# A graph layer on one core: 109 sorted chunks in five classes in place of 94, and steps of one chunk with one group of sorted columns

## The chip, the cores and the metric

One core of one Trainium2 chip runs the whole program in one launch. The metric is the device time of that launch in microseconds; three executions of the kernel before gave 2406.23 to 2417.98 us, with a median of 2410.16. Each execution's profile also gives the span of the instructions and the clock that was granted to TensorE.

## The reference, cut to what matters

Two graph layers over the same 200,000 edges and 6,250 nodes with 128 features. The edges arrive sorted by destination; the sources are random. Destinations are dense at low node numbers (a number is 6250 times the square of a uniform draw), so an early chunk of edges reaches few nodes. The first layer averages edge features by destination, the second is the one that the change is in:

```python
h = relu(ln(x @ W1 + b1, g1, bt1))
row, col = edge_index            # sources, destinations (sorted)
h_src = h[row]
ef = concatenate([h_src, h[col]], axis=1)
w = sigmoid(relu(ef @ We1 + be1) @ We2 + be2)[:, 0]
aggr = segment_sum(w[:, None] * h_src, col, num_segments=n)
gate = sigmoid(concatenate([h, aggr], axis=-1) @ Wg + bg)
out = ln(gate * aggr + (1.0 - gate) * h, g2, bt2)
```

So every edge needs two rows of its source (the row of `h @ We1_src`, and the row of `h`), one row of its destination (`h @ We1_dst + be1`), a dot product of 128 with `We2` behind a relu, a sigmoid, and a weighted addition into its destination's column.

## The kernel before, in words

The program is written out for five engines with explicit semaphores. `done(name)` is a semaphore that the producer of `name` raises by one, `need(eng, name, n)` makes an engine wait for item n of it, and `run_stages(n, [(delay, f), ...])` (near the end of the file) writes out a software pipeline: in iteration t each `f` is called for step t minus its delay, in the order of the list.

A **chunk** is 512 edges, 128 lanes (partitions) by J = 4; there are 391. The first edge loop (layer one) takes pairs of chunks from a ring that SyncE fills, ends at about 385 us, and beside it the later sorting is prepared: GpSimd, VectorE and TensorE rank the edges of the first 94 chunks (`rank_in`, `rank_totals`, `rank_pick`, lines 880 to 910; `scan` and `before_` on VectorE). A stretch of node work follows, which writes two tables to HBM: `src_table` with a node's two source rows, 1 KB together, and `dst_table` with the destination rows in three bf16 parts.

The second edge loop treats two kinds of chunks.

**Gathered chunks**, 297 of them. GpSimd issues four indirect DMAs a chunk (line 969), 128 rows of 1 KB each, into one of ten slots; the slots of a pair are free once the weighted sums of the pair five steps back are made (line 962). A step is two chunks (`pair_chunks`), so there are 149 steps, and the engines do, for step q:

- VectorE, iteration q: `hot_t` makes the one-hot of destinations (line 1949); iteration q + 2: `logits`, the relu and dot of the 8 lane groups of both chunks in one pair of operations over 1024 elements (`edge_dots`, lines 562 and 564); iteration q + 3: `weigh_`, 8 small operations (line 568) that place each weight in a 40-wide window; iteration q + 5: `acc2` adds each chunk's window to the sums (line 577).
- TensorE, iteration q + 1: `hidden_mm` (destination parts, line 550) and, last in the iteration, `hidden_sum` (adds the gathered source part, line 556); iteration q + 4: `wsum` (weighted sums, line 573).
- ScalarE: `edge_weight` (sigmoid, line 1179).
- SyncE loads the destination windows (line 814) and the relative rows (line 752).

**Sorted chunks**, the first 94, in four classes of 39, 19, 19 and 17 chunks. Their edges are not gathered. They are placed in cells by source block (a block is 128 nodes, there are 49): a class has `cap` columns of 128 cells in each block, four in the first class and two in the others. A class is sorted with one-hots (`sort_rows` on VectorE, line 1909; `sort_columns` on ScalarE, lines 1188 and 1191; `sort_mm` on TensorE, line 1434), ten tokens (lane groups) a step in the first class and three in the others. Then a **rider** (a group of four columns: one block of the first class, two blocks of the others) rides on a step of gathered chunks. For a rider, ScalarE makes one-hots of sources and destinations (`cell_hots`, lines 1207 and 1209; `place_sources`, lines 1217 and 1220), TensorE picks the source and destination rows with 8 matmuls (16 records, as each float32 matmul makes two) into a bank of its own (`rider_mm`, lines 1455 and 1456), VectorE makes their dots, 512 elements wide, in a pair of operations of its own inside `logits`, and places the weights (`cell_weigh`, line 1959); TensorE sums them by node (`cell_sums_mm`, line 1477), ScalarE moves the sums (`sums_out`, line 1198), and TensorE folds them with the block's `h` two steps later (`fold`, line 1485). SyncE loads each rider's blocks and columns (lines 784, 786 and 794). There are 49 + 3 x 25 = 124 riders; the first rides on step 23, and from there each step has one.

SyncE's order in the loop is fixed by hand: chunk by chunk, with the riders' loads put in at steps counted from the rider's own.

## Time and profile before

| | us |
|---|---|
| median of three executions | 2410.16 |
| lowest, highest | 2406.23, 2417.98 |
| the profiled execution | 2417.22 |
| its span, first to last instruction | 2415.5 |
| mean granted clock of TensorE, share of 2.4 GHz | 0.795 |

| engine | busy us | share |
|---|---|---|
| TensorE (PE) | 1871.6 | 77% |
| VectorE (DVE) | 1675.7 | 69% |
| GpSimd (POOL) | 1404.9 | 58% |
| ScalarE (ACT) | 1100.8 | 46% |

PE, PEld (its weight loads), DVE, ACT, POOL and SP are the engines' names in the rows. A row of a timeline has the start and the duration in us, engine, line, operation, what is written and read, shapes and a count where like instructions are merged, and in brackets the engine's idle time before it and what ended that: "issue" means that the profile shows nothing that the engine waited for, "remote" a semaphore whose writer could not be named. A row of a table of stretches has the busy us of each engine with its instructions, then the granted clock (1.00 is 2.4 GHz, 0.50 is 1.2 GHz), the busy share of the DMA engines and the GB/s.

### The profile page before, as it was taken

How to read it: one execution, taken by the hardware profiler on the slowest of the kernel's cores; microseconds unless marked ns; L12 is line 12 of the kernel's file. 1: busy time of each engine (PE TensorE's matmuls, PEld its weight loads, DVE VectorE, ACT ScalarE, POOL GpSimd, SP SyncE). 2: the span in 40 equal slices, each digit the busy share in tenths (PEclk: the TensorE clock that was granted, in tenths of full speed). 3: DMA queues.
4: the chain of work that ended last, by engine and by line, in shares of the span. 5: the costliest groups of instructions: out<-in, count | busy, mean ns of one | idle time of the engine just before them, and what ended most of it. 6: DMA issues, size and time to landing. Idle time of an engine off the chain costs nothing.

```text
span 2415.5 us, 44754 instructions
## 1 busy us (share of the span) xinstructions
PE 1871.6 (77%) x14694; PEld 1751.2 (72%) x14695; DVE 1675.7 (69%) x4900; ACT 1100.8 (46%) x2658; POOL 1404.9 (58%) x1430
## 2 busy tenths in 40 slices
PE   4999986737876778787887788888788887888880
PEld 3787875536776778787877788887788877778760
DVE  7788877749865667766676676766676656666666
ACT  2566646635511444444444444454444433444325
POOL 4555304855666666566656666665666666666635
PEclk9999996968766777777777777777777777777785
DMA  7899990453434445455454545554555555555511
GB/s 277 291 329 330 341 306 13 160 149 103 120 111 133 137 136 151 139 148 150 140 142 138 150 150 165 152 149 145 150 162 157 163 149 160 158 163 154 149 32 53
DMA packets 278514, 392.87 MB, mean 163 GB/s; under 512 B 74753, under 2 KB 178436, under 8 KB 278155
## 3 DMA queue, kind: packets, MB, share of 16 engines
q1 hardware_dynamic: 218783, 230.00, 30.0%
q0 software_dynamic: 57024, 155.79, 22.3%
q10 hardware_dynamic: 2476, 4.22, 0.5%
q8 instruction: 119, 1.95, 0.3%
q14 instruction: 112, 0.92, 0.1%
HBM read 374.69 MB, written 15.12 MB: 161 GB/s over the span
## 4 chain that ended last, share of the span: by engine, by line
PE 67%; issue 17%; POOL 6%; DVE 6%; another core or an unknown queue 2%; ACT 1%; DVEq 1%; DMA 0%; SPq 0%; ACTq 0%; POOLq 0%
PE psum L573 13%; PE psum L556 12%; PE psum L1455 9%; PE psum L1456 9%; PE psum L521 8%; PE psum L1477 5%; POOL x_rows L969 4%; PE psum L550 2%; PE psum L1342 2%; PE psum L1485 2%; PE psum L1434 1%; PE psum L1372 1%; DVE stats L1821 1%; POOL ring L969 1%
## 5 line engine op out<-in xcount | busy, mean ns | idle before, releaser
L969 POOL DMA_INDIRECT x_rows<-src_table,lane_src x720 | 690.3, 959 | 429.6 <-issue 193.3
L562 DVE SCALAR_TENSOR_TENSOR psum<-psum,we_all 128x1024 f32<-128x1024 f32 (+1 forms) x273 | 272.6, 999 | 374.7 <-remote 317.9
L1179 ACT ACTIVATE weight<-logit,be_all 128x12 f32<-128x12 f32 (+2 forms) x149 | 45.2, 303 | 751.5 <-DVE logit L564 513.9
L573 PE MATMUL psum<-weighted,x_rows 128*128 128x40 f32 x1440 | 226.2, 292 | 153.4 <-issue 150.4
L1455 PE MATMUL psum<-ring,sums 128*128 128x128 f32 x980 | 315.3, 419 | 36.1 <-issue 35.8
L573 PEld LDWEIGHTS psum<-weighted,x_rows 128*128 128x128 f32 x1440 | 211.7, 214 | 153.3 <-issue 152.4
L577 DVE TENSOR_TENSOR sums<-sums,psum 128x128 f32 (+4 forms) x812 | 201.1, 248 | 173.9 <-issue 110.8
L1456 PE MATMUL psum<-ring,sums 128*128 128x128 f32 x980 | 303.1, 409 | 16.1 <-issue 15.8
L969 POOL DMA_INDIRECT late_gathers<-src_table,lane_src x232 | 222.7, 960 | 139.7 <-issue 61.9
L969 POOL DMA_INDIRECT ring<-src_table,lane_src x236 | 225.6, 956 | 130.0 <-issue 63.7
L1455 PEld LDWEIGHTS psum<-ring,sums 128*128 128x128 f32 x980 | 256.3, 316 | 50.1 <-issue 50.1
L564 DVE TENSOR_REDUCE logit<-psum 128x8 f32<-128x1024 f32 (+1 forms) x273 | 266.9, 978 | 20.5 <-issue 0.4
L1456 PEld LDWEIGHTS psum<-ring,sums 128*128 128x128 f32 x980 | 257.6, 320 | 22.2 <-issue 22.2
L568 DVE TENSOR_SCALAR weighted<-iota,lane_dst,weight 128x40 f32<-128x40 f32 x1188 | 271.8, 326 | 0.0
L556 PE MATMUL psum<-x_rows,ident 128*128 128x128 f32 x1440 | 232.3, 324 | 14.7 <-issue 13.2
L521 PE MATMUL psum<-ring 128*64 128x128 f32 x3128 | 220.1, 284 | 26.0 <-issue 21.0
L556 PEld LDWEIGHTS psum<-x_rows,ident 128*128 128x128 f32 x1440 | 225.3, 244 | 19.0 <-issue 19.0
L521 PEld LDWEIGHTS psum<-ring 128*64 128x64 f32 x3128 | 172.9, 139 | 50.5 <-issue 31.6
L1207 ACT ACTIVATE sums<-ring,sums 128x1024 f32<-128x1024 bf16 (+1 forms) x124 | 141.2, 1138 | 110.1 <-PE psum L1456 85.3
L1217 ACT ACTIVATE sums<-sums 128x128 f32<-128x128 f32 x490 | 155.5, 395 | 0.0
L1909 DVE TENSOR_SCALAR sums<-sums,src_low 128x128 bf16<-128x128 bf16 x376 | 124.2, 335 | 33.1 <-remote 30.0
L1209 ACT ACTIVATE sums<-sums,ones 128x1024 f32<-128x1024 f32 (+1 forms) x124 | 141.3, 1139 | 9.1 <-issue 0.7
(266 smaller groups left out, 3439.9 us busy)
## 6 DMA issues: line engine op xcount, KB each, us to landing
ring<-in_edge_attr SPq DMA_DIRECT2D x195, 512.0 KB, 5.5
ring<-rel_table SPq DMA_DIRECT2D x74, 512.0 KB
ring<-cell_table SPq DMA_DIRECT2D x121, 256.0 KB
ring<-src_table SPq DMA_DIRECT2D x144, 128.0 KB
x_rows<-src_table,lane_src POOLq DMA_INDIRECT x720
ring<-dst_table SPq DMA_DIRECT2D x297, 32.0 KB
ring<-src_table SPq DMA_DIRECT2D x104, 64.0 KB
src_table<-ring SPq DMA_DIRECT2D x12, 512.0 KB, 2.9
```

The lines of the kernel that those rows point to most:

```text
L521: last = eng.matmul(out, hot[:, j, :], v[:, j, :], start=(j == 0), stop=(j == J - 1), skip_group_check=True)
L556: last = eng.matmul(out[:, j, :], ident[:, :], rows_[:, j, 0:P], start=False, stop=True, skip_group_check=True)
L562: eng.scalar_tensor_tensor(hid, hid, 0.0, wide["we2"][:, :].unsqueeze(1).to_broadcast([P, n, P]), ALU.max, ALU.mult)
L564: return eng.tensor_reduce(out, hid, AX.X, ALU.add)
L568: last = eng.tensor_scalar(out[:, j, :], iota1[:, 0:W], dst[:, j:j + 1], wt[:, j:j + 1], ALU.is_equal, ALU.mult)
L573: last = eng.matmul(out, rows_[:, j, P:2 * P], hot[:, j, :], start=(j == 0), stop=(j == J - 1))
L577: return eng.tensor_tensor(table[..., bass.ds(start, width)], table[..., bass.ds(start, width)], part, ALU.add)
L969: eng.indirect_dma_start(gathered(c)[:, j, :], None, src_table, bass.IndirectOffsetOnAxis(ap=lane_src[:, t:t + 1], axis=0)).then_inc(gathe ...
L1209: eng.activation(hots, hots, ACT.Relu, bias=ones[:, 0:1], scale=-1.0).then_inc(done("cell_hot"), 1)
L1217: eng.activation(place_src[:, u % 2, i, :], iota_s, ACT.Abs, bias=cell[:, 0, at_ + i:at_ + i + 1], scale=-1.0)
L1455: eng.matmul(o, node_hot[:, u % 2, 0, e], src_part[:, u % U_SLOTS, col_block(u, i), :], start=True, stop=False, skip_group_check=True)
L1456: last = eng.matmul(o, node_hot[:, u % 2, 1, e], base_dst[:, k % 2, :], start=False, stop=True, skip_group_check=True)
```

## The change

The sorted chunks go from 94 to 109, in five classes of 41, 19, 19, 16 and 14; the spans of nodes that a class may reach go from 64, 80, 112, 128 to 80, 96, 128, 128, 128. A step now has a list of chunks: a step with a rider takes one chunk, a step without one takes two. On a rider step the rider's four columns stand in the second of the step's two banks, where the second chunk would be, so one pair of dots operations and one sigmoid serve chunk and rider. The riders are spread evenly over the steps, so that steps of two chunks lie between. The gathers' slots are counted by chunks, with a semaphore for each slot; GpSimd waits, every second chunk, for the weighted sum of the step whose chunk had the slot. SyncE's loads in the loop are put in a list with the step at which each may go, and sorted by it. Tokens sorted a step go from 10 and 3 to 9 and 2. Some buffers move, and the ranking covers 436 tokens without padding.

```diff
-CLASSES = ((0, 39, 4), (39, 19, 2), (58, 19, 2), (77, 17, 2))
-SPANS = (64, 80, 112, P)
-SORTED = 94
+CLASSES = ((0, 41, 4), (41, 19, 2), (60, 19, 2), (79, 16, 2), (95, 14, 2))
+SPANS = (80, 96, P, P, P)
+SORTED = 109
...
-        SORT_STEPS = [10] + [3] * (n_classes - 1)
+        SORT_STEPS = [9] + [2] * (n_classes - 1)
...
+        later_chunks = n_gather - 2 * RIDE_AT
+        n_steps = RIDE_AT + n_riders + -(-(later_chunks - n_riders) // 2)
...
+        step_chunks, step_of = [], []
+        for q in range(n_steps):
+            some = range(len(step_of), min(len(step_of) + (1 if q in riders else 2), n_gather))
+            step_chunks.append(some)
+            step_of += [q] * len(some)
...
-        gather_in = [[sem(f"s_gather_in{i}_{j}") for j in range(2)] for i in range(G_SLOTS // 2)]
+        gather_in = [sem(f"s_gather_in{i}") for i in range(G_SLOTS)]
...
+        def hidden(q, k):
+            return bank[2 * (q % 2) + k].rearrange("p (j f) -> p j f", j=J)
...
-        cell_hidden = bank[5][:, :].rearrange("p (k f) -> p k f", k=COLS)
+        def step_rows(q):
+            return len(step_chunks[q]) * J + (rider_cols(riders[q]) if q in riders else 0)
...
+            loads = []
+            for b in range(-(-n_gather // Q_BATCH)):
+                c = b * Q_BATCH
+                loads.append((step_of[c - Q_SLOTS + Q_BATCH - 1] + 1.0 if c >= Q_SLOTS else -1.0, len(loads), windows_load, b))
+            for k in range(R_SLOTS, -(-n_gather // R_BATCH)):
+                loads.append((step_of[(k - R_SLOTS + 1) * R_BATCH - 1], len(loads), rel_reload, k))
+            for k in range(n_classes):
+                freed = ride(last_rider[k - 2]) + 1.0 if k >= 2 else 0.0
+                cells_time = max(CELLS_OUT[k] + 0.5, freed)
+                loads.append((cells_time, len(loads), cells_out, k))
+                for u in range(first_rider[k], last_rider[k] + 1):
+                    rider_time = max(cells_time, ride(u - U_SLOTS) + 1.2 if u >= U_SLOTS else 0.0)
+                    loads.append((rider_time, len(loads), rider_load, u))
+                    loads.append((max(rider_time, ride(u - U_SLOTS) + FOLD_LAG + 4.3 if u >= U_SLOTS else 0.0), len(loads), h_load, u))
+            for _, _, load_, item in sorted(loads, key=lambda x: x[0:2]):
+                load_(item)
...
             for c in range(n_gather):
-                if c % 2 == 0:
-                    need(eng, "wsum", c // 2 - G_SLOTS // 2)
+                if c % 2 == 0 and c >= G_SLOTS:
+                    need(eng, "wsum", step_of[min(c + 1, n_gather - 1) - G_SLOTS])
...
             def rider_mm(q):
-                need(eng, "cell_logit", u - 1)
...
-                    o = cell_hidden[:, i, :]
+                    o = hidden(q, 1)[:, i, :]
...
             def hidden_sum(q):
-                for j in range(2):
-                    eng.wait_ge(gather_in[q % (G_SLOTS // 2)][j], 32 * sum(len(pair_chunks(i)) for i in range(q % (G_SLOTS // 2), q + 1, G_SLOTS // 2)))
-                for c in pair_chunks(q):
-                    last = add_src_part(eng, hidden(c), gathered(c))
+                for k, c in enumerate(step_chunks[q]):
+                    eng.wait_ge(gather_in[c % G_SLOTS], 16 * J * (c // G_SLOTS + 1))
+                    last = add_src_part(eng, hidden(q, k), gathered(c))
...
             def logits(q):
                 if q in riders:
-                    u = riders[q]
-                    need(eng, "weight", q - 4)
-                    need(eng, "rider_hidden", u)
-                    edge_dots(eng, logit[:, q % 4, 2, 0:rider_cols(u)], cell_hidden[:, 0:rider_cols(u), :]).then_inc(done("cell_logit"), 1)
+                    need(eng, "rider_hidden", riders[q])
                 need(eng, "hidden_sum", q)
-                n = len(pair_chunks(q))
                 need(eng, "weight", q - 4)
-                edge_dots(eng, logit[:, q % 4, 0:n, :].rearrange("p c j -> p (c j)"), hidden_pair(q)).then_inc(done("logit"), 1)
+                edge_dots(eng, logit[:, q % 4, :, :].rearrange("p c j -> p (c j)")[:, 0:step_rows(q)], hidden_step(q)).then_inc(done("logit"), 1)
```

The other functions of the loop (`hot_t`, `hidden_mm`, `wsum`, `weigh_`, `acc2`, `edge_weight`) change in the same manner, from the two chunks of a pair to `step_chunks[q]`.

## Rows read from the trace of the kernel before

**Rows 1.** The page's engine totals, and its chain by engine.
```profile
PE 1871.6 (77%) x14694; PEld 1751.2 (72%) x14695; DVE 1675.7 (69%) x4900; ACT 1100.8 (46%) x2658; POOL 1404.9 (58%) x1430
PE 67%; issue 17%; POOL 6%; DVE 6%; another core or an unknown queue 2%; ACT 1%; DVEq 1%; DMA 0%; SPq 0%; ACTq 0%; POOLq 0%
```
**Rows 2.** One source line, L969: some gathers (ns, first and last start), POOL's idle time before.
```profile
L969 POOL DMA_INDIRECT ring<-src_table,lane_src x236: 943/949/1387, 505.5 to 2308.6; - x118
...
  PE psum L573: 283.3, 100
  remote: 85.6, 40
```
**Rows 3.** Timeline of POOL: first gathers of bursts 17, 23, 26, 108, 138; burst 138's second, last.
```profile
698.50 0.95 POOL L969 DMA_INDIRECT x_rows<-src_table,lane_src  x1 [2.06 <-remote]
...
767.02 0.95 POOL L969 DMA_INDIRECT ring<-src_table,lane_src  x1 [0.30 <-issue]
...
804.13 0.95 POOL L969 DMA_INDIRECT x_rows<-src_table,lane_src  x1 [4.24 <-PE psum L573]
...
1824.40 1.26 POOL L969 DMA_INDIRECT ring<-src_table,lane_src  x1 [1.98 <-remote]
...
2185.13 0.97 POOL L969 DMA_INDIRECT ring<-src_table,lane_src  x1 [2.14 <-remote]
2186.40 0.95 POOL L969 DMA_INDIRECT ring<-src_table,lane_src  x1 [0.30 <-issue]
...
2193.92 0.95 POOL L969 DMA_INDIRECT ring<-src_table,lane_src  x1 [0.30 <-issue]
```
**Rows 4.** Table of stretches: PE, PEld, DVE, ACT, POOL busy; clock, DMA share, GB/s.
```profile
121.00:242.00 121.00, 114.74 (x1626) 96.20 (x1622) 98.23 (x220) 76.29 (x271) 65.37 (x57) 1.00 0.95 329
...
725.00:785.00 60.00, 38.44 (x213) 36.06 (x212) 30.78 (x88) 10.01 (x21) 39.92 (x43) 0.61 0.47 132
906.00:1027.00 121.00, 96.90 (x671) 95.12 (x671) 87.33 (x251) 57.28 (x124) 73.94 (x78) 0.78 0.50 145
2114.00:2234.00 120.00, 99.20 (x685) 96.00 (x684) 75.88 (x196) 50.41 (x105) 76.88 (x82) 0.78 0.54 159
1253.90:1258.80 4.90, 3.54 (x36) 3.57 (x35) 4.47 (x16) 2.51 (x6) 3.68 (x5) 1.00 0.77 187
1259.50:1265.80 6.30, 5.28 (x25) 5.11 (x25) 5.82 (x17) 2.42 (x8) 2.84 (x3) 0.50 0.47 152
```
**Rows 5.** Timeline of PE in a step with a rider; weighted sums of a later step.
```profile
1261.88 0.78 PE L1455 MATMUL psum<-ring,sums 128*128 128x128 f32 x2
...
1265.43 2.37 PE L556 MATMUL psum<-x_rows,ident 128*128 128x128 f32 x16
...
1267.97 0.61 PE L550 MATMUL psum<-ring,onehot_t 120*128 120x128 bf16 x8
...
1268.64 1.06 PE L1477 MATMUL psum<-sums 128*128 128x64 f32 x8
...
1271.56 0.20 PE L573 MATMUL psum<-weighted,late_gathers 128*128 128x40 f32 x1 [1.11 <-issue]
...
2180.27 1.88 PE L573 MATMUL psum<-weighted,ring 128*128 128x40 f32 x16
```
**Rows 6.** Timeline of DVE in the same step with a rider.
```profile
1262.74 0.20 DVE L577 TENSOR_TENSOR sums<-sums,psum 128x40 f32 x1 [0.15 <-issue]
...
1264.72 1.10 DVE L1959 TENSOR_SCALAR ring<-sums,weight 128x64 f32<-128x64 f32 x4
1265.68 1.77 DVE L568 TENSOR_SCALAR weighted<-iota,lane_dst,weight 128x40 f32<-128x40 f32 x8
1267.36 0.68 DVE L562 SCALAR_TENSOR_TENSOR psum<-psum,we_all 128x512 f32<-128x512 f32 x1
1268.12 0.69 DVE L564 TENSOR_REDUCE logit<-psum 128x4 f32<-128x512 f32 x1
1272.32 1.23 DVE L562 SCALAR_TENSOR_TENSOR psum<-psum,we_all 128x1024 f32<-128x1024 f32 x1 [3.51 <-remote]
```

More of the change, by code:

```diff
@@ L63, in gnn_pair @@
     CAP0 = CLASSES[0][2]
[L65 to L70 removed]
+    class_first = [first * J for first, _, _ in CLASSES]
+    class_end = [(first + n) * J for first, n, _ in CLASSES]
+    rank_tokens = tokens
+    assert class_first == [0] + class_end[:-1] and class_end[-1] == tokens and tokens < 2048
+    assert all(cap == CLASSES[1][2] for _, _, cap in CLASSES[1:])
     n_couples = -(-n_blocks // 2)
@@ L306, in gnn_pair @@
         spent_i = [a.bitcast(I32) for a in spent]
-        iota_s = yard(P)
+        iota_s = x_rows_flat[:, full_blocks * P:(full_blocks + 1) * P]
+        assert full_blocks < n_blocks and own_slots * SLOT <= full_blocks * P
         iota_col = yard(2)
@@ L815, in _, with windows_load @@
-            for q in range(n_steps, n_steps + 6):
-                if q in rider_loads:
-                    rider_load(rider_loads[q])
-                if q in h_loads:
-                    h_load(h_loads[q])
+            regs = None
+            def windows_load(b):
+                nonlocal regs
+                for c in range(b * Q_BATCH, min((b + 1) * Q_BATCH, n_gather)):
+                    if c % REGS == 0:
+                        regs = load_starts(start3_row, SORTED + c, SP)
+                    if c == b * Q_BATCH and c >= Q_SLOTS:
+                        need(eng, "hidden", step_of[c - Q_SLOTS + Q_BATCH - 1])
+                    eng.dma_start(window[:, c % Q_SLOTS, :], dst_table[bass.ds(regs[c % REGS], WIN_ROWS), :]).then_inc(window_batch(c)[0], 16)
@@ L887, in rank_totals @@
                 need(eng, "hot", scan_at(i, n - 1))
-                eng.tensor_copy(ends[:, some, 1:n_classes + 1], running[:, i % 2, 0:n, rank_tokens0 - 1:rank_tokens:rank_span])
+                for k, end in enumerate(class_end):
+                    eng.tensor_copy(ends[:, some, k + 1:k + 2], running[:, i % 2, 0:n, end - 1:end])
                 eng.drain()
@@ L1723, in ranked @@
                     eng.drain()
-                    for first, end, cap in ((0, rank_tokens0, CAP0), (rank_tokens0, tokens, CLASSES[1][2])):
+                    for first, end, cap in ((0, class_end[0], CAP0), (class_end[0], tokens, CLASSES[1][2])):
                         eng.scalar_tensor_tensor(pos[:, first:end], spent[1][:, first:end], float(cap * P), spent[3][:, first:end], ALU.mult, ALU.add)
@@ L1979, in weigh_ @@
                     cell_weigh(riders[q], q)
-                for k in range(len(pair_chunks(q))):
-                    last = weigh(eng, weighted[:, q % 3, k, :, :], lane_dst[:, c + k, :], weight[:, q % 4, k, :])
+                for k, c in enumerate(step_chunks[q]):
+                    last = weigh(eng, weighted[:, q % 3, k, :, :], lane_dst[:, SORTED + c, :], weight[:, q % 4, k, :])
                 last.then_inc(done("weigh"), 1)
@@ L1997, in acc2 @@
                     add_window(eng, aggr, base, n, folded_out(q)[:, 0:n])
-                for c in pair_chunks(q):
+                for k, c in enumerate(step_chunks[q]):
+                    if k and c % REGS == 0:
+                        regs = load_starts(start_row, SORTED + c, DVE)
                     eng.drain()
-                    last = add_window(eng, aggr, regs[c % REGS], W, window_out(c))
+                    last = add_window(eng, aggr, regs[c % REGS], W, window_out(q, k))
                 last.then_inc(done("acc2"), 1)
```

116 lines of the change are left out of this document (42 added, 74 removed).

## The prediction

> **What bounds the kernel now.** I read the page's engine totals and its chain first [rows 1]: PE is busy for 77% of the span and makes 67% of the chain, 17% of the chain is "issue" (nothing in the profile releases it). That points at PE, so I asked next what sets the pace of the second edge loop, which runs from about 474 us to 2309 us [rows 2]. Its GpSimd queue issues four gathers a chunk, 1188 in all for 297 chunks, and the pace is read from their start times [rows 3]. A gather is issued every 1.25 us (2185.13, 2186.40, last of the eight 2193.92), so a pair of chunks costs POOL 8 x 1.25 = 10.0 us, and then POOL waits some 2.1 us for a weighted sum. Those waits come to 283.3 + 85.6 us over the loop [rows 2]. With 8 gathers a burst, the period of a pair follows: burst 17 starts at 698.50, burst 23 at 767.02: 11.42 us, where steps have no sorted columns yet; burst 26 at 804.13, burst 108 at 1824.40: 12.44 us, with columns and sorting; burst 138 at 2185.13: 12.02 us, with columns, without sorting.
>
> The stage table [rows 4] gives what PE did in those periods. Without columns: 38.44 of 60 us, so 7.3 us busy and 4.1 idle in a period of 11.42. Columns without sorting: 99.20 of 120, so 9.9 busy and 2.1 idle of 12.02. Columns with sorting: 96.90 of 121, so 10.0 busy and 2.5 idle of 12.44. So 2.6 us more PE work lengthened the period by only 0.6 us: the rest was taken from PE's idle time. A step is paced by the burst of gathers and the answer to it, and PE's idle time is what is left over, not a cost of its own. The step in close-up [rows 5] shows that idle time in the middle of the weighted sums (1.11 us before a lone matmul, by "issue"); DVE waits beside it for 3.51 us [rows 6]. What PE is short of there, the rows do not show.
>
> **The change, part by part.** Sizes follow from the code. Sorted chunks go from 94 to 109, so gathered ones from 297 to 282: 7.5 pairs fewer. Column groups ("riders") go from 49 + 3 x 25 = 124 to 49 + 4 x 25 = 149. Steps go from 149 to 26 + 149 + 41 = 216: 26 of two chunks before the first rider, then 190 steps with 231 chunks, 149 of one chunk and a rider and 41 of two chunks. Before, 23 steps had no rider. Per pair of chunks in the rider stretch there are now 149/115.5 = 1.29 rider steps and 0.355 steps of two chunks, where one step was.
>
> POOL: 10.0 us a pair, as before. Its wait is now on the step of the chunk ten places back; ten chunks used to be five steps and are 10 x 190/231 = 8.2 steps. A slot is held for about four steps (sources added one iteration after the step's number, weighted sum four after), so gathers may run some five chunks ahead where it was two.
>
> PE, at the mixture of clocks seen: one chunk costs half of 2.37 (sources), half of 0.61 (destinations), half of 1.88 (weighted sum): 2.4 us. A rider costs 3.55 us (1261.88 to 1265.43) and 1.06 for its sums [rows 5]. From 9.95 a rider step of one chunk is 7.55, a two-chunk step without a rider 5.35, and a pair costs 1.29 x 7.55 + 0.355 x 5.35 = 11.6 us, against 9.95. This is the price of the change: a column holds fewer edges than a gathered lane group, since 14 chunks (56 columns) become 25 x 4 = 98.
>
> DVE: 87.33 of 121 is 9.0 us a period with sorting, 75.88 of 120 is 7.6 without [rows 4], so three sorted tokens cost 1.4. One chunk fewer saves half of 1.77 (weighting), 0.35 (window, with its gap) and some 0.2; the shared dots save the narrow pair, 1267.36 to 1268.81, 1.45 us [rows 6]. So a rider step is 7.6 - 1.45 - 1.45 = 4.7, with two tokens 5.6; a two-chunk step 7.6 - 1.45 - 1.1 (placing columns) - 0.3 = 4.8. Some 135 of the 190 steps sort, so the pair costs 1.29 x 5.4 + 0.355 x 5.4 = 8.9 us. ACT: 5.9 with sorting, 5.0 without [rows 4]; its work belongs to the rider, so 1.29 x 5.5 + 0.3 = 7.4. Both fit in 12 us, hidden behind gathers and PE; if that cover went they would set 9 us a pair, no loss.
>
> SP is given a sorted list of loads. Per pair it issues 1.29 groups of three rider loads where it issued one, the same windows and reloads; what it is late for would be the next rider's sources. I take 0: in the rows read here POOL waits for weighted sums, DVE and PE for nothing that SP loads. If SP were late, the step would wait for the landing, which is rival C's side of the range.
>
> The ranking in the first stage handles 436 tokens in place of 384 and five classes. POOL is busy 65.37 of 121 us there, DVE 98.23, and the DMA share is 0.95 [rows 4]: edge loads set that stage, and 13% more ranking stays under them; uncovered it would be at most 13% of POOL's 65 us a window, some 25 us over the stage. I take 0. One sorting start is longer by 60 tokens on a dozen small DVE operations: 1 us. Three extra steps before the first rider have the period they had.
>
> **The sum.** Bursts 0 to 25 keep their time. From burst 26 (804.13) to the last gather (2308.6, [rows 2]) the loop took 1506 us for 122.5 pairs, 12.3 each. Afterwards it is 115 pairs of U. Bounds for U: not under POOL's 10.0; not over PE's 11.6 plus today's 2.5 us idle, 14.1. The nearest rows are the three periods: 2.6 us of PE work cost 0.6 us, so 1.65 us more costs 0.4, and U = 12.3 + 0.4 = 12.7 if nothing else changes; the longer lead of the gathers speaks for less, down to 12.3. I take 12.5. 115 x 12.5 = 1437, a gain of 69 us, less 1: 2417.2 - 68 = 2349 for the profiled execution. That one stands 7 us above the median of the three runs, 2410.2, so the forecast is **2342 us**. In general the time is 905 + 115 U, and U = 13.1 is break-even.
>
> **A rule beside the rows.** PE ran at full clock until its idle stretch (granted clock 1.00 from 1253.9 to 1258.8) and at half after it (0.50 from 1259.5 to 1265.8) [rows 4], and the rider's matmuls fall in the half. My 11.6 us keeps that mixture; with the rider's matmuls at full clock, half of 3.55, the pair is 11.6 - 1.29 x 1.8 = 9.3 us. The Trainium skill ("TensorE: Matmul & The Clock Gate", section "HAM oscillation — how this bites in real kernels") says that waits between bursts of matmuls put PE back to the slow clock in each iteration, and that a restructured loop without the waits stays warm. The trace agrees as far as the fall goes; whether shorter steps avoid it no run here shows.
>
> **Rivals.** A, the forecast: gathers still pace the pairs, and PE's idle time absorbs most of the new work. For it: the period moved 0.6 us for 2.6 us of PE work. Against it: only 2.1 to 2.5 us of cover are left, and 1.65 of them are spent. Its own range is U = 12.0 to 12.9: 2285 to 2388.
>
> B, the lead of the gathers frees PE: POOL no longer waits each burst, the idle time goes and with it the half clock; PE 9.3, POOL 10.0 and DVE 8.9 then run nearly side by side, U = 10.7, 2135 us. For it: slots were the only thing that POOL waited for. Against it: in the steps without riders PE had 4 us to spare and the period was still 11.42.
>
> C, slower: PE's idle time is not cover but a fixed cost of its own, per burst, and the half clock stays. Then U = 11.6 + 2.1 to 2.5, 13.9: 2503 us. It decides from U = 13.1, that is when more than 1.5 us of idle a pair remains. For it: PE is the busiest engine and "issue" 17% of its chain. Against it: the idle time halved when riders began.
>
> D, the two cancel: U between 13.0 and 13.2. That the change would not do what it says is no case of its own: the counts follow from the code, unless a class overflowed its cells or its span. The fullest class has 430 edges a block for 512 places, and the fifth spans some 117 nodes of 128; I give it one in a hundred, inside C.
>
> **Chances.** A 0.48, B 0.13, D 0.12, C 0.27. Half a per cent, 12 us, is about what a measurement of this kernel tells from no change. So faster 0.61, same 0.12, slower 0.27. The range reaches into B and C until about one in ten is left out at either end: 2210 to 2465 us (U 11.35 to 13.55); A alone would be 2285 to 2388.
>
> **What would show it.** In the new profile: 1128 gathers; bursts of eight still about 12.5 us apart after burst 26, POOL waiting about 2 us in each; PE busy about 11.6 us of each pair with under 1 us idle. B shows as bursts 10 to 11 us apart, and a mean granted clock well above 0.78. C shows as idle "issue" time of 2 us a pair beside a PE busy for 11.6. One dots operation of 1024 in place of 512 and 1024 a rider step, DVE near 8.9 us a pair. The prediction is wrong if pairs are over 13.1 us apart, or if another engine than PE or POOL (SP's late loads, ACT's chain of column work) ends the waits.

## The result, and the profile after

The changed kernel takes 2569.4 us (median of ten executions, 2547.41 to 2580.34) beside 2412.8 us for the kernel before: a ratio of 1.062, 95% interval 1.058 to 1.066, slower by 157 us where 68 us faster was forecast. Its profiled execution took 2565.6 us. The experiments were run in five sets, each beside the kernel before, which took 2414 and 2424 us in two of them and 2527 to 2534 us in the other three (2533 and 2424 us on one and the same chip), with no trace of it there, so times are compared within a set, and where they are not, the text says so.

The same views as in the numbered rows of the kernel before follow for the changed kernel. The page's engine totals and chain [rows 1]:

```profile
PE 1959.9 (76%) x15150; PEld 1789.6 (70%) x15151; DVE 1748.6 (68%) x5038; ACT 1257.5 (49%) x3071; POOL 1362.5 (53%) x1415
...
PE 69%; issue 18%; DVE 6%; another core or an unknown queue 2%; ACT 2%; DVEq 1%; SPq 1%; DMA 0%; ACTq 0%; POOL 0%; POOLq 0%
```

The bound has the same name as before, and "issue" is still 18% of the chain. The gather line (now line 983; 565, 559, 582, 1464, 1465 and 1486 were 556, 550, 573, 1455, 1456 and 1477), by count, first and last start, and what ended GpSimd's waits [rows 2]:

```profile
L983 POOL DMA_INDIRECT x_rows<-src_table,lane_src x680: 940/946/1737, 488.0 to 2450.2; - x170
L983 POOL DMA_INDIRECT ring<-src_table,lane_src x224: 940/946/1240, 519.3 to 2421.6; - x112
L983 POOL DMA_INDIRECT late_gathers<-src_table,lane_src x224: 940/946/1132, 540.5 to 2435.6; - x112
...
  PE psum L582: 453.4, 75
  issue: 303.4, 996
  remote: 119.4, 55
```

There are 1128 gathers, as counted, but GpSimd waits 453.4 us for weighted sums and 119.4 us for a semaphore without a name where it waited 283.3 and 85.6: it no longer sets the pace. GpSimd's timeline [rows 3], burst 26 first, one burst with the wait behind it, and burst 108:

```profile
825.98 0.94 POOL L983 DMA_INDIRECT x_rows<-src_table,lane_src  x1 [3.38 <-remote]
...
1060.24 0.94 POOL L983 DMA_INDIRECT ring<-src_table,lane_src  x1 [2.27 <-PE psum L582]
1061.49 0.95 POOL L983 DMA_INDIRECT ring<-src_table,lane_src  x1 [0.30 <-issue]
...
1069.00 0.94 POOL L983 DMA_INDIRECT ring<-src_table,lane_src  x1 [0.30 <-issue]
1076.84 0.94 POOL L983 DMA_INDIRECT late_gathers<-src_table,lane_src  x1 [6.90 <-PE psum L582]
...
1998.12 0.94 POOL L983 DMA_INDIRECT ring<-src_table,lane_src  x1 [5.16 <-PE psum L582]
```

From burst 26 to burst 108 the period is (1998.12 - 825.98) / 82 = 14.29 us, where it was 12.44. Eight gathers still take 10 us; what grew is the wait. Busy time by stage, with a close-up of one stall and of the 7 us behind it [rows 4]:

```profile
740.00:800.00 60.00, 39.85 (x252) 36.26 (x253) 30.99 (x77) 3.12 (x9) 38.71 (x40) 0.70 0.49 142
906.00:1027.00 121.00, 98.60 (x665) 93.20 (x665) 85.20 (x247) 66.94 (x150) 66.93 (x70) 0.81 0.46 135
2100.00:2220.00 120.00, 98.01 (x642) 91.63 (x642) 73.40 (x197) 54.10 (x121) 64.06 (x68) 0.78 0.50 145
...
1066.60:1072.00 5.40, 1.85 (x13) 1.56 (x12) 4.65 (x16) 0.52 (x3) 2.73 (x3) 1.00 0.49 165
1072.00:1079.00 7.00, 7.00 (x39) 6.99 (x38) 5.61 (x16) 6.73 (x17) 1.85 (x2) 0.53 0.28 83
```

PE's share of busy time, 98.60 of 121, is what it was (96.90); per pair that is now 11.6 us busy and 2.6 idle. In the close-up PE idles for 3.55 of 5.40 us, and then works without a break at a granted clock of 0.53. PE's timeline in that stretch [rows 5]:

```profile
1066.67 0.39 PE L1465 MATMUL psum<-ring,sums 128*128 128x128 f32 x2
1067.36 0.36 PE L565 MATMUL psum<-x_rows,ident 128*128 128x128 f32 x1 [0.31 <-issue]
1068.77 0.27 PE L565 MATMUL psum<-x_rows,ident 128*128 128x128 f32 x1 [1.04 <-issue]
1070.19 0.40 PE L565 MATMUL psum<-x_rows,ident 128*128 128x128 f32 x2 [1.16 <-issue]
1071.63 0.61 PE L565 MATMUL psum<-x_rows,ident 128*128 128x128 f32 x4 [1.04 <-issue]
1072.08 0.38 PE L1444 MATMUL psum<-sums 128*98 128x256 bf16 x2
1072.29 0.47 PE L559 MATMUL psum<-ring,onehot_t 120*128 120x128 bf16 x4
...
1073.01 1.85 PE L582 MATMUL psum<-weighted,late_gathers 128*128 128x40 f32 x8
```

Lone matmuls of one and the same chunk start 1.4 us apart, and the profile shows nothing that they waited for. VectorE works on beside them (4.65 of 5.40 us). Set beside GpSimd's rows: the row of gathers began at 1060.24; seven microseconds of matmuls ran without a gap; the first gap is behind the sixth gather; the last gather starts at 1069.00, and PE is free again at 1071.6. The kernel before has a gap of the same kind in [rows 5]. Such gaps are called the stall below.

### The profile page after: what moved, and what is told of

Read it like the earlier page. It is cut to its first block, busy times and chain, and to the rows that moved or that the text cites. A ratio compares the mean times of both kernels' runs of the same rounds, so it can differ in the third digit from the quotient of the medians.

```text
span 2563.8 us, 46451 instructions
## 1 busy us (share of the span) xinstructions
PE 1959.9 (76%) x15150; PEld 1789.6 (70%) x15151; DVE 1748.6 (68%) x5038; ACT 1257.5 (49%) x3071; POOL 1362.5 (53%) x1415
## 4 chain that ended last, share of the span: by engine, by line
PE 69%; issue 18%; DVE 6%; another core or an unknown queue 2%; ACT 2%; DVEq 1%; SPq 1%; DMA 0%; ACTq 0%; POOL 0%; POOLq 0%
PE psum L565 14%; PE psum L582 11%; PE psum L530 8%; PE psum L1464 7%; PE psum L1486 7%; PE psum L1465 7%; PE psum L559 4%; PE psum L1444 4%; PE psum L1494 3%; PE psum L1352 2%; PE psum L1382 1%; DVE stats L1826 1%; PE psum L538 1%; DVE ring L1838 1%
## 5 line engine op out<-in xcount | busy, mean ns | idle before, releaser
L983 POOL DMA_INDIRECT x_rows<-src_table,lane_src x680 | 649.6, 955 | 555.4 <-PE psum L582 292.7
L571 DVE SCALAR_TENSOR_TENSOR psum<-psum,we_all 128x1024 f32<-128x1024 f32 x216 | 264.9, 1227 | 432.4 <-remote 245.6
L586 DVE TENSOR_TENSOR sums<-sums,psum 128x128 f32 (+3 forms) x822 | 206.9, 252 | 172.3 <-issue 98.6
L1464 PE MATMUL psum<-ring,sums 128*128 128x128 f32 x1176 | 287.6, 328 | 38.7 <-issue 38.4
L1465 PE MATMUL psum<-ring,sums 128*128 128x128 f32 x1176 | 278.6, 318 | 45.2 <-issue 44.7
L573 DVE TENSOR_REDUCE logit<-psum 128x8 f32<-128x1024 f32 x216 | 263.0, 1217 | 17.4 <-issue 1.7
L1465 PEld LDWEIGHTS psum<-ring,sums 128*128 128x128 f32 x1176 | 220.7, 231 | 56.5 <-issue 56.3
L1189 ACT ACTIVATE weight<-logit,be_all 128x8 f32<-128x8 f32 x216 | 63.6, 295 | 372.5 <-DVE logit L573 193.5
L1464 PEld LDWEIGHTS psum<-ring,sums 128*128 128x128 f32 x1176 | 219.1, 230 | 35.9 <-issue 35.6
L1227 ACT ACTIVATE sums<-x_rows,sums 128x128 f32<-128x128 f32 x588 | 186.7, 393 | 98.6 <-remote 95.7
L559 PE MATMUL psum<-ring,onehot_t 120*128 120x128 bf16 x1128 | 134.0, 253 | 90.6 <-issue 77.0
L1217 ACT ACTIVATE sums<-ring,sums 128x1024 f32<-128x1024 bf16 (+1 forms) x149 | 167.7, 1126 | 40.2 <-PE psum L1465 24.7
```

The costliest lines, as they stand in the source:

```text
L559: last = eng.matmul(out[:, j, :], hot_t[:, j, :], win, start=(j == 0), stop=False, skip_group_check=True)
L571: eng.scalar_tensor_tensor(hid, hid, 0.0, wide["we2"][:, :].unsqueeze(1).to_broadcast([P, n, P]), ALU.max, ALU.mult)
L573: return eng.tensor_reduce(out, hid, AX.X, ALU.add)
L586: return eng.tensor_tensor(table[..., bass.ds(start, width)], table[..., bass.ds(start, width)], part, ALU.add)
L983: eng.indirect_dma_start(gathered(c)[:, j, :], None, src_table, bass.IndirectOffsetOnAxis(ap=lane_src[:, t:t + 1], axis=0)).then_inc(gathe ...
L1227: eng.activation(place_src[:, u % 2, i, :], iota_s, ACT.Abs, bias=cell[:, 0, at_ + i:at_ + i + 1], scale=-1.0)
```

## The experiments

Two tables worked out from the traces carry most of what follows. The first divides PE's time from the first destination matmul of the 61st gathered chunk to that of the 241st by 90 pairs; the clock is that of 900 to 1800 us.

```
run                                    pair   PE busy  idle   clock
before                                12.40   10.07    2.33   0.77
changed                               14.26   11.50    2.76   0.80
e1   before, source picks twice       13.84   11.56    2.28   0.75
e2   changed, 94 chunks, 4 classes    13.03   10.59    2.44   0.76
e3   changed, no source picks         13.63   10.82    2.81   0.73
e4   changed, one gather of four      10.40    9.23    1.18   0.94
e5   changed, rows of 64 bytes        14.62   11.66    2.97   0.79
e6   e4, plain loads for the rest     10.41    9.24    1.17   0.94
e7   changed, wait at every chunk     12.58   10.35    2.23   0.85
e10  e7 and a pause of 1.1 us         12.45   10.54    1.91   0.87
e12  before and a pause of 1.1 us     12.24   10.18    2.06   0.80
e15  e7 and a pause of 0.6 us         12.40   10.34    2.06   0.86
e16  changed and a pause of 1.1 us    12.37   10.39    1.97   0.88
```

The second sorts PE's gaps over 0.3 us between 870 and 2000 us by the place, in its row, of the last gather that had started when the gap began (a row: starts under 1.6 us apart). Each entry is the time at that place in us, behind the last gather of a row 2.6 us at most, and the gaps that began there as a share of it; a gap counts whole, also where it runs on into the next place (e7 has some rows of up to 12, left out here).

```
place in the row      1     2     3     4     5     6     7     8
before             124 0% 125 0% 123 0% 114 2% 122 8% 111 18% 105 48% 218 57%
changed             99 1%  99 2%  98 0%  98 7%  98 19% 98 35%  98 31% 203 61%
e5, short rows      97 3%  97 2%  97 0%  97 2%  97 14% 97 35%  97 37% 203 65%
e7, wait each      175 2% 171 1% 172 2% 287 9%  49 49% 49 55%  49 34%  96 72%
```

In the kernel before 204 of 206 us of such gaps begin behind the fifth gather of a row or later, and all of them end by "issue".

**e1: more PE work in the kernel before, nothing else.**

```diff
                 for i in range(rider_cols(u)):
                     o = cell_hidden[:, i, :]
+                    eng.matmul(o, node_hot[:, u % 2, 0, e], src_part[...], start=True, stop=True, ...)
                     eng.matmul(o, node_hot[:, u % 2, 0, e], src_part[...], start=True, stop=False, ...)
```

> The kernel before, with the four source picks of every rider made twice (the second overwrites the first), so PE has 4 float32 matmuls more a pair and nothing else changes. By the rows, half of 3.55 us, 1.8 us a pair at half clock, 0.9 us at full clock, on 124 pairs. If PE's idle time is cover, as the forecast had it (2.6 us of PE work cost 0.6 us of period), the pair goes from 12.3 to about 12.7 us and the time from 2410 to about 2460 us. If the idle time is a fixed part that no work can use (rival C), the pair goes to between 13.2 and 14.1 us and the time to between 2520 and 2630 us.

2602.7 us against 2413.9, ratio 1.079 (1.074 to 1.084). Pairs went up by 1.44 us for 1.49 us of busy time, and the idle time stayed (2.28 for 2.33). PE's idle time took in none of the work: rival C's reading, and the second expectation, in the kernel before itself.

**e2: the new steps with the old classes.**

```diff
-CLASSES = ((0, 41, 4), (41, 19, 2), (60, 19, 2), (79, 16, 2), (95, 14, 2))
-SPANS = (80, 96, P, P, P)
-SORTED = 109
+CLASSES = ((0, 39, 4), (39, 19, 2), (58, 19, 2), (77, 17, 2))
+SPANS = (64, 80, 112, P)
+SORTED = 94
```

> The changed kernel's steps (one chunk and a rider, or two chunks) with the four classes and 94 sorted chunks of before: 124 riders, 297 gathered chunks, 211 steps. If the loss lies in the number of columns, this is near the kernel before, 2410 us, or a little below it, and the first gather is back at 474 us. If the loss lies in the steps themselves (1.5 steps a pair in place of 1), pairs stay above 13.5 us and the time above 2540 us. If PE's busy time plus a fixed idle time sets the pair, it is 0.99 x 7.55 + 0.51 x 5.35 + 2.3 = 12.5 us, about 2430 us.

2535.8 us, ratio 1.052 (1.046 to 1.058): with the same gathers and riders as before, the new steps and what comes with them (9 and 2 tokens sorted a step, the order of the loads, the wait for the later of two steps) cost most of the loss. The third expectation, some 2430 us from busy time and a fixed idle time, was missed by 106 us. From the 61st to the 241st chunk pairs are 0.63 us longer than in the kernel before, 0.52 of it busy time; from the 241st to the 289th they rose to 13.8 us with 3.3 idle. That is more of the stall: between 1900 and 2400 us 112 of PE's 117 idle us end by "issue" in gaps over 0.3 us, and three rows of gathers run to 16. The first gather starts at 468.8 us, where the changed kernel has 488.0 and the kernel before 473.9: ranking 109 chunks in five classes costs some 19 us ahead of the loop.

**e3: less PE work in the changed kernel.**

```diff
-                    eng.matmul(o, node_hot[:, u % 2, 0, e], src_part[...], start=True, stop=False, ...)
-                    last = eng.matmul(o, node_hot[:, u % 2, 1, e], base_dst[...], start=False, stop=True, ...)
+                    last = eng.matmul(o, node_hot[:, u % 2, 1, e], base_dst[...], start=True, stop=True, ...)
```

> The changed kernel without the four source picks of each rider (it leaves out the source half of the sorted edges' hidden rows, so their weights are others). PE loses 1.29 x 1.8 = 2.3 us a pair at half clock, 1.2 us at full clock. If PE's busy time plus a fixed idle time sets the pair, it falls from 14.2 to between 11.9 and 13.0 us, and the time to between 2305 and 2430 us. If something else paces it (gathers, DVE, ScalarE), the pair falls by under 0.8 us and the time stays above 2475 us.

2496.4 us in one run. By its numbers that is the second expectation (pairs fell by 0.63 us, under 0.8), but not by its reason, that another engine paces the pair: PE's busy time itself fell by only 0.68 us where 1.2 to 2.3 were expected, and idle time stayed (2.81 for 2.76). So idle time is again no cover, but work taken out does not come back in full: the granted clock fell from 0.80 to 0.73, and the rest of the work took longer. Why it fell, no run shows.

**e4 to e6: what it is in the gathers.** e4 issues one of a chunk's four gathers from the 21st chunk on. e5 keeps all four and cuts each to 128 rows of 64 bytes. e6 is e4 with the other three lane groups loaded by SyncE in one plain DMA.

```diff
 e4
-                for j in range(J):
+                for j in range(J if c < 2 * G_SLOTS else 1):
 e5
+                        eng.indirect_dma_start(gathered(c)[:, j, 0:16], None, src_table.rearrange("n (a b) -> (n a) b", b=16), ...)
 e6
+                eng.dma_start(gathered(c)[:, 1:J, :], src_table[first:first + (J - 1) * P, :]...)
```

> The changed kernel with one gather of four from the 21st gathered chunk on (the other three lane groups of a slot keep older rows, so sums are others). PE, DVE and ScalarE do all that they did. If PE's idle stretches in the loop come with the gathers, they vanish: PE's busy share goes from 0.80 to over 0.95 and pairs come to 11.6 us or below, the time to 2270 us or below. If they belong to the steps (waits between engines), pairs stay between 13.5 and 14.2 us, the time over 2480 us.

> The changed kernel with all its gathers, but from the 21st gathered chunk on each fetches 128 rows of 64 bytes in place of 1 KB (so sources and sums are others). The number of indirect DMAs, GpSimd's time and every wait stay. If the bytes that the gathers move are what stalls PE, this is near the run with one gather of four: pairs about 10.4 us, under 2150 us. If it is the gathers as such (their issue and their descriptors, whatever they carry), pairs stay between 13 and 14.3 us, the time between 2430 and 2570 us.

> The changed kernel with one gather of four from the 21st gathered chunk on, and the other three lane groups of each slot loaded by SyncE with one plain DMA of 128 x 3 rows of 1 KB from fixed rows (so sources and sums are others). The bytes written to the slots are those of the changed kernel. If the bytes stall PE, pairs go back towards 14 us, the time over 2400 us. If it is GpSimd's indirect gathers, it stays near the run with one gather of four: pairs 10 to 11 us, under 2150 us.

e4 took 2042.1 us: 527 us, a fifth of the kernel, went with three quarters of the gathers. Its stages, columns as above:

```profile
906.00:1027.00 121.00, 105.98 (x913) 101.63 (x912) 110.62 (x324) 86.49 (x189) 22.76 (x24) 0.96 0.39 112
1300.00:1420.00 120.00, 106.36 (x923) 102.15 (x923) 110.03 (x325) 88.77 (x209) 21.64 (x23) 0.97 0.43 127
```

DVE is now the busiest engine, at over 91%, PE's share is 0.89 where over 0.95 was expected, and the clock is 0.96. The idle time did not vanish: 1.18 us a pair stayed, in part waits for DVE. Busy time fell from 11.5 to 9.23 us a pair with the same matmuls: 2.3 us of a pair went with the lower clock (0.80 for 0.94), 1.6 us were idle time. e6 took 2037.6 us, with these stages:

```profile
906.00:1027.00 121.00, 108.53 (x930) 105.05 (x929) 109.62 (x318) 87.02 (x193) 22.69 (x24) 0.94 0.64 188
1300.00:1420.00 120.00, 106.09 (x920) 101.58 (x917) 110.41 (x326) 88.12 (x209) 22.69 (x24) 0.97 0.68 205
```

The DMA engines move 188 and 205 GB/s in place of 112 and 127, so the plain loads bring 76 and 78 GB/s, about what the bytes of the gathers are in the changed kernel (135 - 63 = 72 GB/s, from e5), and pairs are the same to 0.01 us. e5, with half the bytes of the changed kernel (63 GB/s against 135 in the stretch from 906 us), took 2609.1 us, somewhat above its range, in a set where the kernel before took 2534, and keeps the stall place by place (second table). So it is not the bytes: it is GpSimd's indirect DMAs as such. Whether plain DMAs issued by GpSimd would do the same was not tried. The Trainium skill ("SBUF — State Buffer", section "SBUF: two separate sides") states that a DMA and a compute engine cannot slow each other at SBUF; for the bytes the two runs agree.

**e7 and e8: shorter rows of gathers.** e7 waits before every chunk for the step whose chunk had its slot. e8 keeps the wait of the changed kernel and puts three tiny writes behind each gather, and a drain behind each chunk.

```diff
 e7
-                if c % 2 == 0 and c >= G_SLOTS:
-                    need(eng, "wsum", step_of[min(c + 1, n_gather - 1) - G_SLOTS])
+                if c >= G_SLOTS:
+                    need(eng, "wsum", step_of[c - G_SLOTS])
 e8
+                    for i in range(3):
+                        eng.memset(spacer[:, 3 * j + i:3 * j + i + 1], 0)
+                eng.drain()
```

> The changed kernel with GpSimd waiting before every chunk for the weighted sum of the step whose chunk had its slot, in place of before every second chunk for the later of two. Bursts of eight gathers break into bursts of four. If PE's idle stretch belongs to the second half of a long burst, it shrinks: idle 1 us a pair in place of 2.7, the time 2350 to 2450 us. If each gather costs PE the same wherever it stands, pairs stay within 0.3 us of 14.2, the time between 2535 and 2590 us.

> The changed kernel with three tiny writes of GpSimd behind every gather, so that gathers start some 1.6 us apart in place of 1.25 (about 13 us a burst of eight, with the same total). If PE stalls because gathers come back to back, its idle time shrinks and its clock rises: pairs 12.5 to 13.5 us, paced by GpSimd, the time 2370 to 2490 us. If each gather costs PE the same, or if the length of the burst sets the stall, pairs go to 14.2 us or above, the time over 2560 us.

e7 took 2381.3 us, ratio 0.941 (0.935 to 0.947); its two repetitions (e9, e17) gave 0.942 and 0.941, at 2385.7 and 2377.9 us. Two lines changed, and the kernel is below the kernel before in all three sets (and below its 2413 us beside the changed kernel too); no set has it beside the changed kernel. The gain did not come as expected: idle time fell by 0.5 us a pair, to 2.23 and not to 1, busy time by 1.15, with a clock of 0.85 for 0.80. PE's timeline shows both conditions in one stretch:

```profile
1055.30 0.29 PE L1486 MATMUL psum<-place_dst,sums 128*128 128x80 f32 x1 [1.84 <-issue]
1056.73 0.29 PE L1486 MATMUL psum<-place_dst,sums 128*128 128x80 f32 x1 [1.14 <-issue]
1058.86 0.29 PE L1486 MATMUL psum<-place_dst,sums 128*128 128x80 f32 x1 [1.83 <-issue]
...
1070.15 1.02 PE L582 MATMUL psum<-weighted,x_rows 128*128 128x40 f32 x8
...
1072.87 1.06 PE L565 MATMUL psum<-ring,ident 128*128 128x128 f32 x8
```

and GpSimd's timeline what goes with each:

```profile
1055.90 0.95 POOL L983 DMA_INDIRECT x_rows<-src_table,lane_src  x1 [0.30 <-issue]
1057.16 0.95 POOL L983 DMA_INDIRECT x_rows<-src_table,lane_src  x1 [0.31 <-issue]
1058.41 0.95 POOL L983 DMA_INDIRECT x_rows<-src_table,lane_src  x1 [0.30 <-issue]
1064.55 0.95 POOL L983 DMA_INDIRECT x_rows<-src_table,lane_src  x1 [5.19 <-PE psum L582]
...
1068.30 0.95 POOL L983 DMA_INDIRECT x_rows<-src_table,lane_src  x1 [0.30 <-issue]
1071.45 0.98 POOL L983 DMA_INDIRECT x_rows<-src_table,lane_src  x1 [2.20 <-PE psum L582]
```

At the end of a row of eight or more PE drops to one matmul in 1.4 or 2.1 us, on another line than above; through the rows of four with 2 us between them that follow it runs without a gap (over 870 to 2000 us, gaps that begin in the first three places of a row are 1 to 2% of the time there). Eight matmuls of line 582 take 1.02 us here and 1.85 us behind a stall.

e8 did not measure what it was meant to. Its gathers kept their 1.26 us (the gap before each fell from 0.30 to 0.15), and the drain cost 2.3 to 2.5 us a chunk, so pairs took 15.3 us and the kernel 2755.2 us. PE's timeline names the new wait, and so does the list of all its waits between 870 and 2000 us:

```profile
1056.28 1.16 PE L566 MATMUL psum<-x_rows,ident 128*128 128x128 f32 x8 [1.96 <-DMA x_rows<-src_table,lane_src]
...
1064.00 2.08 PE L566 MATMUL psum<-x_rows,ident 128*128 128x128 f32 x8 [4.12 <-DMA x_rows<-src_table,lane_src]
...
PE psum L566 <- DMA x_rows<-src_table,lane_src: 208.4, 76, 6.0
PE psum L566 <- DMA late_gathers<-src_table,lane_src: 75.0, 27, 5.6
PE psum L566 <- DMA ring<-src_table,lane_src: 62.8, 19, 5.4
```

Here PE idles for gathers that have not landed, and no gap over 0.3 us ends by "issue", where in the changed kernel 214.6 of 216.6 us do: rows of four that have landed before the next one starts do not stall it at all, though nothing is gained at that pace.

**e9 to e12: pause, wait and classes in one set.**

```diff
 e10 (to e7) and e12 (to the kernel before), behind the four gathers of a chunk
+                for i in range(2):
+                    need(eng, "space", 2 * c + i - 1)
+                    eng.memset(far_onehot3[:, :, :], 0.0).then_inc(done("space"), 1)
```

e12 has one semaphore for a pair's gathers besides. e11 is e2 with e7's wait.

> The kernel with a wait before every chunk once more, beside the next three on the same chip. Ratio to the kernel before as in its first run, 0.941, if that holds on another chip: between 0.925 and 0.96; pairs about 12.5 us, PE idle about 2.2 us of it, all of it in rows of more than four gathers.

> The same with two writes of GpSimd (about 1.1 us together) behind the four gathers of each chunk, so that no row of gathers without a gap is longer than four. If only the length of the row matters, PE's idle time of the rows from the fifth gather on goes, some 1.5 us a pair; GpSimd alone then takes 10.0 + 2.2 = 12.2 us a pair, so pairs come to 12.2 to 12.5 us, the time within 2% of the run without pauses, with a higher clock. If a gap helps only when all gathers have landed (2.4 us behind the last issue), rows go on building up over the short pauses: idle stays at 2.2 us or more and pairs at 13 us or more, over 2.5% slower than without pauses.

> The steps of the changed kernel with a wait before every chunk and the 94 chunks in four classes of before: 297 gathered chunks, 124 riders. If the wait cures the stall here as well, pairs go from 13.1 to about 12 us, 148.5 of them; with a first gather 19 us earlier the time is within 1.5% of the run with five classes. If the five classes are what the wait pays through (fewer gathers), it is over 2% slower than that.

> The kernel before, with the two writes of GpSimd (about 1.1 us) behind every chunk, so that the eight gathers of a pair are two rows of four (and one semaphore for a pair's gathers in place of two). If rows of more than four gathers stall PE, its idle time falls from 2.4 to under 1 us a pair by the trace's unexplained part and the granted clock rises above 0.85, but GpSimd takes 12.2 us a pair: pairs 12.2 to 12.6, the ratio to the kernel before 0.985 to 1.02. If the stall is a fixed price of eight gathers, 2.2 us of GpSimd work come on top: pairs 13.5 us or more, ratio 1.07 or more.

Against 2532.8 us: e9 2385.7 us; e10 2339.2 us, ratio 0.924 (0.921 to 0.927); e11 2446.0 us, 0.965 (0.961 to 0.970); e12 2386.1 us, 0.943 (0.940 to 0.946), repeated in e18 with 0.944. Two things follow. The 109 chunks in five classes pay once the rows are cut: e9 is 2.5% below e11, and e10 2.0% below e12 (which has the old steps besides). And work given to GpSimd makes both kernels faster than they are without it (e10 against e9, e12 against the kernel before), so a stall is no fixed price of eight gathers. But the idle time fell little, in e12 to 2.06 us and in e10 to 1.91, and the clock of e12 rose only to 0.80: the expected 1 us and 0.85 were not reached, nor was the fall of 1.5 us that e10 should have brought. e12's ratio is below both of its ranges as the kernel before took 2532.8 us in this set; beside 2413 us it would be 0.989. Of e9's 194 us of gaps, 30 begin in rows of four, where all were expected in longer ones.

**e13 to e16: one more set, beside 2424.2 us.** e13 and e14 are the changed kernel and the kernel before; e15 is e10 with one write; e16 is the changed kernel with the two writes and its own wait.

> The changed kernel unaltered, so that it stands on the chip of the next three. In the later runs the kernel before took about 2533 us where it took 2413 us in the first; the ratio of the changed kernel to it should be 1.06 if both slow down alike, about 2690 us. If the stall costs a fixed time for each row of eight gathers, the changed kernel (7.5 rows fewer) slows a little less: ratio 1.04 to 1.06.

> The kernel before unaltered, for its trace on the same chip. If the 120 us that it takes more here are PE's stall, PE's idle time in the loop is up from 2.4 us a pair to about 3.2 us, all of it from the fifth gather of a row on, and the stages ahead of the loop and behind it keep their times.

> The changed kernel with the wait before every chunk and one write of GpSimd (0.6 us) behind each four gathers in place of two. GpSimd's own time is then 11.2 us a pair. If 0.6 us of gap is enough to end a row, pairs come to 11.3 to 11.9 us, the ratio to the kernel before 0.88 to 0.905. If the gap must be longer, rows build up over it: pairs 12.3 to 12.8 us, the ratio 0.925 to 0.945, between the run without pauses and a little below it.

> The changed kernel with the two writes (1.1 us) behind each chunk's gathers, and its own wait before every second chunk. If the gap alone is the cure, it is within 1.5% of the run with wait and pause, ratio 0.92 to 0.94. If the wait before each chunk is needed as well (an earlier start of the gathers of single chunks), it is over 2.5% slower than that: ratio 0.95 or more.

e13 took 2573.6 us, 1.064 (1.057 to 1.071). e16 took 2310.2 us, 0.955 (0.950 to 0.960): 263 us below e13, for 564 writes on GpSimd that serve nothing. e15 took 2341.7 us, 0.967 (0.961 to 0.973). With 0.6 us GpSimd alone would allow 11.2 us a pair, and pairs stay at 12.40: PE's gaps stand at all four places of a row (10, 17, 16 and 19% of the time there), so 0.6 us does not end a row. With 1.1 us (2, 9, 16 and 24%) it ends it in part, and the pace is GpSimd's own, 12.2 us (bursts 26 to 108 of e16 are 12.12 us apart on average). The gaps that are left are stall and no waits for gathers: between 870 and 2000 us 153 of 163 us of them end by "issue", none by a landing. Whether the wait at every chunk adds to the pause is not settled: by the times e16 is 1.2% below e10, the first expectation, by the ratios 3.4% above it (0.955 for 0.924), the second, and the two stand in different sets. Stages of e16:

```profile
1300.00:1420.00 120.00, 103.41 (x788) 100.07 (x787) 97.38 (x269) 76.45 (x180) 95.60 (x118) 0.88 0.57 171
1700.00:1820.00 120.00, 97.28 (x731) 92.01 (x731) 94.64 (x261) 71.47 (x168) 93.80 (x117) 0.89 0.57 167
```

e14 took 2415.6 us with pairs of 12.32 and 2.28 idle, so it shows nothing of the sets where that kernel takes 2530.

**e17 and e18** repeat e7 and e12.

> The kernel with a wait before every chunk, beside a kernel before that may take 2424 us as in the last set or 2533 us as in the two sets in which this kernel ran (2381 and 2386 us). If those sets slowed every kernel alike, it takes about 2282 us where the kernel before takes 2424, ratio 0.94. If they slowed the kernel before alone, it stays at 2380 us and the ratio is about 0.98.

> The kernel before with the two writes of GpSimd behind every chunk. If those sets slowed every kernel alike, it takes about 2287 us where the kernel before takes 2424, ratio 0.943. If they slowed the kernel before alone, it stays at 2386 us and the ratio is about 0.985. The changed kernel with the pauses alone took 2310 us; if 109 sorted chunks pay once the stall is cut, this one is above that.

e17 and e18 gave 2377.9 and 2384.2 us against 2527.4. Whether they would be faster still beside 2424 us stays open; against 2413 us, the lowest one, e18 would still be 0.988, e17 0.985 and e10 0.969.

## Why the prediction was wrong

The forecast for the profiled execution was 2349 us; it took 2565.6, 217 us more. From burst 26 to the last gather the loop took 2450.2 - 826.0 = 1624 us for 115 pairs, 14.12 each, where 12.5 was taken: 187 us of the 217. The other 30 are terms taken as 0: 14 us ahead of the first gather (488.0 for 473.9), 8 in bursts 0 to 25, 7 behind the last gather, less the 1 us that was forecast; and 1.5 us of the sum itself, which takes 1506 us for the loop before where its own rows give 2308.6 - 804.1 = 1504.5.

**The counts** of gathers, riders and steps came out. **PE's busy time** of 11.6 us a pair came out, 11.50, at the mixture of clocks that was carried over. **GpSimd's** 10.0 us came out; its wait, put at 2, became 4.2. **DVE**, put at 8.9, took 85.20 of 121 us, 10.0 a pair, and **ACT**, put at 7.4, 7.9; neither set the end. SP's loads did not either.

**The step that failed** is the sum: "The nearest rows are the three periods: 2.6 us of PE work cost 0.6 us, so 1.65 us more costs 0.4". It takes PE's idle time for cover that new work fills. With columns it is the stall, and there a microsecond of PE work costs a microsecond: e1, 1.49 us of work, 1.44 of period. The step without columns, from which the 0.6 us were taken, had little spare time of another kind. These are PE's waits in its stretch, 725 to 785 us (total, number, longest); the first, second and fourth row are 18.8 of PE's 21.6 idle us:

```profile
PE psum L556 <- issue: 10.8, 12, 1.7
PE psum L573 <- issue: 6.8, 5, 1.9
PE psum L573 <- DMA late_gathers<-src_table,lane_src: 1.5, 1, 1.5
PE psum L550 <- issue: 1.2, 2, 0.7
```

GpSimd issued up to 16 gathers there without a gap (721.64 to 740.41 us), so the stall was longer, and with columns the rows are of eight. That it fell because the rows got shorter is argued from these rows; no run varied it there. The idle time that the prediction called cover, and whose cause it left open ("What PE is short of there, the rows do not show"), was the whole question. The rows held a hint that was read past: idle time ended by "issue" in the middle of a chunk's matmuls is a poor witness of slack, since the profile shows nothing that the next matmul waited for.

**Rival C** had the mechanism: a fixed idle time for each burst, the half clock with it, a pair of 13.9 us, 2503 us. It was given 0.27. It missed the 0.2 us more of U and the 30 us outside the loop, and that the idle time belongs to rows of gathers, mostly from the fifth on, which the second table and e4 to e8 showed; the changed kernel, which waits for the later of two steps, kept them at eight.

**B** had the right term for PE and the wrong cause. With few gathers PE takes 9.23 us a pair (forecast 9.3) at a clock of 0.96, but the longer lead of the gathers did not bring that about. The granted clock was 1.00 in the stall (1066.6 to 1072 us) and 0.53 behind it, and 0.96 and 0.97 in e4, where most of the idle time is gone; shorter steps alone did not bring that (0.80). The Trainium skill ("TensorE: Matmul & The Clock Gate", section "HAM oscillation — how this bites in real kernels") states of a kernel that waits for DMA between bursts of matmuls that each wait puts PE back to the slow clock; these traces agree in the direction.

**The ranking** was taken as hidden under edge loads with 25 us as the most it could cost. e2 puts 19 us on it, against 5 us that other moves gained (468.8 for 473.9).

## What to carry to other kernels

Idle time of the busiest engine that ends by "issue" is not cover until a run with a little more work on that engine shows it: e1, one line, would have decided this case. When a change makes steps uneven, look at what it does to the length of the bursts another engine issues, not only to their number. Where TensorE works beside GpSimd's indirect gathers, try to break rows of gathers at four, by finer waits or a short pause; here a pause of 1.1 us was worth 10% of the changed kernel (e16 against e13), with part of the stall left.

## What the runs showed of the hardware

A row of back-to-back indirect DMAs on GpSimd (1.25 us each) leaves TensorE alone for about four of them in the kernels with rows of eight (0 to 7% of the time there) and then, more often the longer it lasts (8 to 19% at the fifth, 57 to 65% behind the eighth), holds it to one matmul in 0.7 to 2.1 us (1050 to 1061 us of e7) until some 2.6 us behind the start of the last gather (1069.00 and 1071.63 us in the changed kernel). It does so on several lines of matmuls and however few bytes the gathers move (63 or 135 GB/s, the stall is the same); some 77 GB/s of plain loads in place of three gathers of four do no such thing. With 1.1 us between rows of four the changed kernel loses 263 us of it; 0.6 us, with the finer wait, left 31 us more than that; a drain behind every four gathers (2.3 to 2.5 us) ends the stall and costs more than it gains.

What TensorE lacks in that time, no run showed. VectorE does not lack it (4.65 of 5.40 us busy in the close-up), and transfers of instructions in flight do not account for it: in the kernel before 101 of them fall between 870 and 2000 us, and 68 of the 91 stalls there (gaps by "issue" under 2.5 us apart taken as one) meet none. More than half of the price is not idle time but longer busy time at the lower clock: against e4, 2.3 us of 3.9 a pair.
